# y turned in 32x32 squares and put together through DRAM, in place of TensorE transposes

**Trace summary.** One profiled execution on the slowest core, in us unless ns is written; L12 is line 12 of the kernel. 1 busy time (PEld: TensorE's weight loads), 2 busy tenths in 40 slices (PEclk: granted clock), 3 DMA queues, 4 the chain that ended last, 5 costly groups with the idle time before them and its releaser, 6 DMA issues.

```text
span 989.6 us, 17190 instructions
## 1 busy us (share of the span) xinstructions
PE 973.5 (98%) x6315; PEld 801.1 (81%) x6315; DVE 717.0 (72%) x1968; ACT 381.9 (39%) x660; POOL 474.1 (48%) x478
## 2 busy tenths in 40 slices
PE   6999999999999999999999999999999999999997
PEld 6888898898886666666666679999999999999996
DVE  7878585775569999999999676666666666666655
ACT  6221121111137877778777662222222222222221
POOL 1455564644459999999998711111111111111110
PEclk9999999999999999999999999999999999999999
DMA  9674755467358766665555471332232332222201
GB/s 353 227 268 163 253 202 199 163 199 238 128 186 222 210 192 188 181 174 141 140 153 148 121 241 55 88 86 85 86 86 86 85 86 86 84 74 81 61 22 42
DMA packets 85410, 145.57 MB, mean 147 GB/s; under 512 B 7352, under 2 KB 46928, under 8 KB 82256
## 3 DMA queue, kind: packets, MB, share of 16 engines
q1 hardware_dynamic: 85328, 144.49, 47.6%
HBM read 93.07 MB, written 50.87 MB: 145 GB/s over the span
## 4 chain that ended last, share of the span: by engine, by line
PE 94%; DVE 3%; ACT 1%; issue 1%; DMA 1%; POOL 0%; SPq 0%; POOLq 0%; DVEq 0%
PE bank L1498 21%; PE bank L1500 21%; PE bank L1499 21%; PE bank L1581 8%; PE bank L1603 8%; PE bank L1619 7%; PE bank L1640 2%; PE bank L1646 1%; PE bank L1784 1%; DVE ln_st L1075 1%; PE bank L1589 1%; PE bank L1649 1%; DMA x_first<-x 1%; DVE wf_l L1395 0%; PE bank L1686 0%
## 5 line engine op out<-in xcount | busy, mean ns | idle before, releaser
L1149 DVE CUSTOM_DVE_ANT_0 bank<-bank,row_mask 128x384 f32<-128x384 f32 (+3 forms) x512 | 234.5, 518 | 35.6 <-PE bank L1581 35.4
L732 POOL TENSOR_TENSOR ln_rs<-ln_ve,minus_half 128x1 f32<-128x1 f32 x51 | 53.0, 1038 | 332.3 <-DVE ln_mm L1084 332.3
L948 ACT ACTIVATE prob<-bank 128x512 f32<-128x512 f32 x320 | 172.8, 600 | 24.9 <-PE bank L1603 16.2
L1500 PE MATMUL bank<-wf_l,xt_h 128*128 128x384 f32 (+3 forms) x384 | 130.1, 339 | 0.0
L1498 PE MATMUL bank<-wf_h,xt_h 128*128 128x384 f32 (+3 forms) x384 | 129.8, 338 | 0.2 <-DVE xt_l L1290 0.2
L1499 PE MATMUL bank<-wf_h,xt_l 128*128 128x384 f32 (+3 forms) x384 | 129.6, 338 | 0.0
L1498 PE MATMUL bank<-xt_h,wq_h 128*128 128x512 f32 x304 | 119.0, 391 | 0.0
L1499 PE MATMUL bank<-xt_h,wq_l 128*128 128x512 f32 x304 | 118.5, 390 | 0.0
L1500 PE MATMUL bank<-xt_l,wq_h 128*128 128x512 f32 x304 | 118.4, 389 | 0.0
L1581 PE MATMUL bank<-k_t,q_t 96*128 96x384 f32 (+3 forms) x512 | 118.0, 328 | 0.0
L804 POOL TENSOR_TENSOR key_sum<-key_sum,prob 128x512 f32<-128x512 f32 x92 | 116.6, 1294 | 0.0
(11 more groups left out here) (131 smaller groups left out, 1932.3 us busy)
## 6 DMA issues: line engine op xcount, KB each, us to landing
q_t<-q_scratch SPq DMA_DIRECT2D x32, 768.0 KB, 5.7
q_scratch<-turn_h SPq DMA_DIRECT2D x32, 512.0 KB, 3.9
q_scratch<-turn SPq DMA_DIRECT2D x16, 512.0 KB, 4.5
att_scratch<-att SPq DMA_DIRECT2D x32, 256.0 KB, 3.2
at_raw<-att_scratch SPq DMA_DIRECT2D x16, 512.0 KB, 4.2
x<-x SPq DMA_DIRECT2D x16, 512.0 KB, 4.3
out<-z SPq DMA_DIRECT2D x15, 512.0 KB, 2.9
den_i<-inv_scratch SPq DMA_DIRECT2D x56, 128.0 KB, 5.1
```

Source lines behind the costliest of these rows:

```text
L732: nc.gpsimd.tensor_tensor(ln_rs[j][:], ln_ve[j][:], minus_half[:], ALU.pow).then_inc(count, 1)
L948: nc.scalar.activation(prob[n % 2][:, i, :, :].rearrange("p h q -> p (h q)"), score_bank(n, i)[:], ACT.Exp, scale=INV_SQRT_HD).then_inc(pr ...
L1149: last = nc.vector.tensor_tensor_reduce(out=row, in0=row, in1=row_mask[:, SEQ - w:SEQ], scale=1.0, scalar=LOWEST, op0=ALU.add, op1=ALU.max ...
L1500: return mm(dst, a_h, w_l, start=False, stop=stop, skip_group_check=True)
```

**Timings so far.**

- time, median of 3 runs: 992.06 us (991.23 to 992.15)
- profiled execution, its own time: 991.46 us
- its span: 989.6 us
- TensorE (PE) busy: 973.5 us, 98%
- VectorE (DVE) busy: 717.0 us, 72%
- ScalarE (ACT) busy: 381.9 us, 39%
- GpSimd (POOL) busy: 474.1 us, 48%
- share of the chain that ended last, PE: 94%
- mean granted clock of TensorE: 0.999

**Task.**

```python
x = x + _layernorm(_L0_attn_ref(_layernorm(x), w_qkv, b_qkv, w_o, b_o))
x = x + _layernorm(_L0_ffn_ref(_layernorm(x), gate_w, base_w, base_b, lora_A, lora_B))

# _L0_ffn_ref
gate_logits = jnp.einsum('bsd,ed->bse', x, gate_w)
weights, selected = jax.lax.top_k(gate_logits, K)              # K = 2 of 8 experts
weights = jax.nn.softmax(weights, axis=2)
result = jnp.einsum('bsd,od->bso', x, base_w) + base_b
w_full = jnp.sum(jax.nn.one_hot(selected, E) * weights[..., None], axis=2)
low = jnp.einsum('bsd,erd->ebsr', x, lora_A)
lora_out = jnp.einsum('ebsr,eor,bse->bso', low, lora_B, w_full)
result = result + SCALING * lora_out
```

**Modification.** For tiles 1 to 14, ScalarE writes the normalised x1 with its 32-column squares in another order, VectorE turns each 32x32 square into a buffer that shares its memory with xt2_l, one DMA stores that to DRAM, and four DMAs (32 partitions each) load it back into y in the order in which y is whole and transposed. The conversions to xt2_h and xt2_l then read y instead of two banks. The transpose of the low-rank part of t-1 moves into the output projection, before its chunk 5. VectorE's order changes: the additions of the feed-forward result come before the low part, the next tile's bias addition waits for the low part, and scale_att follows the statistics of y. The feed-forward product waits for the two halves one by one. Tiles 0 and 15 keep the TensorE transposes.

```diff
--- before.py
+++ after.py
@@ -60,6 +60,9 @@
 FIRST = [SCORES.index((kc, kc)) for kc in range(TT)]
 FFN_ORDER = (6, 0, 1, 3, 4, 2, 5, 7)
 SPILL = 256
+SQUARE = 32
+LOW_AT = 5
+SIDES = P // SQUARE
 X1 = 3
 LN = 3
 
@@ -124,6 +127,11 @@
         eng.wait_ge(sem, value)
 
 
+def by_dma(t):
+
+    return 1 <= t < NT - 1
+
+
 def ffn_cols(t):
 
     return LAST_COLS if t == NT - 1 else FFN_COLS
@@ -136,6 +144,7 @@
     att_scratch = nc.dram_tensor("att_scratch", [BATCH, KV, P, SEQ], F32).ap()
     den_scratch = nc.dram_tensor("den_scratch", [BATCH, KV, REP, SEQ], F32).ap()
     stat_scratch = nc.dram_tensor("stat_scratch", [BATCH - 1, 2, SEQ], F32).ap()
+    y_scratch = nc.dram_tensor("y_scratch", [NT, P, D], F32).ap()
     inv_scratch = nc.dram_tensor("inv_scratch", [BATCH, KV, REP, SEQ], F32).ap()
 
     with ExitStack() as ctx:
@@ -269,6 +278,7 @@
         x1 = [m(f"x1_{j}", [P, D]) for j in range(2)] + [x1_last]
         m = Map(sums_at, 2 * D * 4)
         xt2_h = m("xt2_h", [P, KC, P], F32R)
+        turned = Map(m.at)("turned", [P, D])
         xt2_l = m("xt2_l", [P, KC, P], F32R)
         m = Map(v_at, 2 * D * 4)
         at_raw = m("at_raw", [P, KC, P])
@@ -366,6 +376,9 @@
         y_step = sem("y_step")
         y_scale = sem("y_scale")
         y_norm = sem("y_norm")
+        y_turned = sem("y_turned")
+        y_stored = sem("y_stored")
+        y_back = sem("y_back")
         xt2_ps = sem("xt2_ps")
         xt2_hi = sem("xt2_hi")
         xt2_ready = sem("xt2_ready")
@@ -438,6 +451,18 @@
         def shift_bank(n):
 
             return bank[RING_BANK["T", n, 0]]
+
+        def y_squares():
+
+            return y[:].rearrange("p (q j c) -> p j q c", q=SIDES, c=SQUARE)
+
+        def y_back_chunks(h):
+
+            return y[:].rearrange("p (i j t) -> p j i t", i=SIDES, t=SQUARE)[:, 4 * h:4 * h + 4]
+
+        def by_square(tile, h):
+
+            return tile[:, 4 * h:4 * h + 4, :].rearrange("p j (i t) -> p j i t", t=SQUARE)
 
         @block.sync
         def _(sp):
@@ -710,10 +735,24 @@
                 sp.wait_ge(last_added, 1)
                 sp.dma_start(out[t][:, 2 * LAST_PART:D], z[:, 2 * LAST_PART:D]).then_inc(out_stored, 16)
 
+            def store_y(t):
+                sp.wait_ge(y_turned, t)
+                sp.dma_start(y_scratch[t], turned[:]).then_inc(y_stored, 16)
+
+            def load_y(t):
+                sp.wait_ge(y_stored, 16 * t)
+                for q in range(SIDES):
+                    src = y_scratch[t].rearrange("(i c) (q f) -> q c i f", c=SQUARE, q=SIDES)[q]
+                    dst = y[SQUARE * q:SQUARE * q + SQUARE, :].rearrange("c (i f) -> c i f", i=SIDES)
+                    sp.dma_start(dst, src).then_inc(y_back, 16)
+
             for t in range(NT + 1):
                 if 0 < t < NT - 2:
                     load_att(t + 2)
                     load_inverses(t + 2)
+                if by_dma(t):
+                    store_y(t)
+                    load_y(t)
                 if t == 2:
                     store_inverses(BATCH - 1)
                 if t > 0:
@@ -1004,11 +1043,19 @@
 
             def normalise_x1(t):
                 act.wait_ge(y_scale, 4 * t + 4)
-                nc.scalar.activation(y[:], x1[t % X1][:], ACT.Identity, bias=ln_nm[0][:], scale=ln_rs[0][:]
-                                     ).then_inc(y_norm, 1)
+                src, dst = x1[t % X1][:], y[:]
+                if by_dma(t):
+                    src, dst = src.rearrange("p (j q c) -> p j q c", q=SIDES, c=SQUARE), y_squares()
+                nc.scalar.activation(dst, src, ACT.Identity, bias=ln_nm[0][:], scale=ln_rs[0][:]).then_inc(y_norm, 1)
 
             def transposed2(t):
-                act.wait_ge(xt2_ps, t + 1)
+                if by_dma(t):
+                    act.wait_ge(ffn_ps, 3 * t)
+                    act.wait_ge(y_back, 16 * SIDES * t)
+                    for h in range(2):
+                        nc.scalar.copy(by_square(xt2_h, h), y_back_chunks(h)).then_inc(xt2_hi, 1)
+                    return
+                act.wait_ge(xt2_ps, 1 if t == 0 else 2)
                 for h in range(2):
                     nc.scalar.copy(xt2_h[:, 4 * h:4 * h + 4, :].rearrange("p c t -> p (c t)"), bank[2 + h][:]
                                    ).then_inc(xt2_hi, 1)
@@ -1047,13 +1094,11 @@
             split_ffn(6)
             split_ffn(7)
             for t in range(NT + 1):
-                if t == NT - 1:
+                if t > 0:
                     low_to_sbuf(t - 1)
                 if 1 <= t < NT:
                     transposed2(t)
                 if t > 0:
-                    if t != NT - 1:
-                        low_to_sbuf(t - 1)
                     if t < NT:
                         normalise_z(t - 1)
                     else:
@@ -1264,8 +1309,10 @@
 
             def project_bias(t, n):
 
-                if n == 0:
-                    wait(dve, xt2_ps, t)
+                if n == 0 and t == 1:
+                    dve.wait_ge(xt2_ps, 1)
+                elif n == 0 and t > 1:
+                    dve.wait_ge(xt2_ready, 2 * t)
                 dve.wait_ge(o_ps, 2 * t + n + 1)
                 cols = slice(HALF * n, HALF * n + HALF)
                 nc.vector.tensor_tensor(y[:, cols], bank[n][:], bo_row[:, cols], ALU.add).then_inc(y_step, 1)
@@ -1286,11 +1333,20 @@
             def lo2(t, halves=(0, 1)):
                 for h in halves:
                     dve.wait_ge(xt2_hi, 2 * t + h + 1)
+                    if by_dma(t):
+                        nc.vector.tensor_tensor(by_square(xt2_l, h), y_back_chunks(h),
+                                                by_square(xt2_h, h).bitcast(F32), ALU.subtract).then_inc(xt2_ready, 1)
+                        continue
                     part = slice(4 * h, 4 * h + 4)
                     nc.vector.tensor_tensor(
                         xt2_l[:, part, :].rearrange("p c t -> p (c t)"), bank[2 + h][:],
                         xt2_h[:, part, :].rearrange("p c t -> p (c t)").bitcast(F32), ALU.subtract
                         ).then_inc(xt2_ready, 1)
+
+            def turn_y(t):
+                dve.wait_ge(ffn_ps, 3 * t)
+                dve.wait_ge(y_norm, 2 * t + 2)
+                nc.vector.transpose(turned[:], y[:]).then_inc(y_turned, 1)
 
             def gate(t):
 
@@ -1313,6 +1369,8 @@
                 step(nc.vector.tensor_tensor(later[:], later[:], equal[:], ALU.add))
                 dve.wait_ge(gate_step, s + 6)
                 step(nc.vector.tensor_reduce(rank[:], later[:], AX_X, ALU.add))
+                if by_dma(t + 1):
+                    turn_y(t + 1)
                 dve.wait_ge(gate_step, s + 7)
                 dve.wait_ge(gate_exp, t + 1)
                 step(nc.vector.scalar_tensor_tensor(out=gate_w[:], in0=rank[:], scalar=1.5, in1=gate_e[:],
@@ -1348,6 +1406,10 @@
 
                 for b in range(first, 3):
                     ffn_add(t, b)
+                ffn_statistics(t)
+
+            def ffn_statistics(t):
+
                 dve.wait_ge(z_step, 9 * t + 3)
                 statistics(z, 1, z_step, 9 * t + 3)
 
@@ -1461,16 +1523,18 @@
                     last_sum(t - 1)
                     last_residual(t - 1)
                 elif t > 0:
+                    low_lo(t - 1)
+                    for b in range(3):
+                        ffn_add(t - 1, b)
+                    ffn_statistics(t - 1)
                     lo2(t)
-                    low_lo(t - 1)
-                    ffn_sum(t - 1)
                 if t > 0 and t + 1 < NT:
                     project_bias(t + 1, 0)
-                if 0 < t < NT - 2:
-                    scale_att(t + 2)
                 if t + 1 < NT:
                     project_bias(t + 1, 1)
                     y_statistics(t + 1)
+                if 0 < t < NT - 2:
+                    scale_att(t + 2)
                 if t == 0:
                     dve.wait_ge(y_scale, 4 * (t + 1) + 2)
                     scale_att(2)
@@ -1739,12 +1803,14 @@
                 if c == KC - 1:
                     last.then_inc(o_ps, 1)
 
-            def project_out(t, n):
+            def project_out(t, n, low_of=None):
 
                 if n == 0:
                     pe.wait_ge(at_ready, t + 1)
                 wait(pe, y_step, 13 * (t - 1) + n + 1)
                 for c in range(KC):
+                    if c == LOW_AT and low_of is not None:
+                        transpose_low(low_of)
                     project_out_chunk(t, n, c)
 
             def project_first(n, c):
@@ -1786,14 +1852,14 @@
                 last.then_inc(xt2_ps, 1)
 
             def ffn(t, blocks=range(3), chunks=range(KC)):
-                order = range(KC) if t == NT - 1 else FFN_ORDER
+                order = FFN_ORDER if t == 0 else range(KC)
                 for b in blocks:
                     at, w = ffn_cols(t)[b]
                     if 0 in chunks:
                         wait(pe, z_step, 9 * (t - 1) + b + 1)
                     for i in chunks:
```

(7 more changed lines are left out.)

**Estimate beforehand.** TensorE was taken to bound the kernel before and, barely, after the change: 992.1 us less 12.6 us for transposes is 979.5 us, plus 2 us for tiles that miss, likeliest 981.5 us, range 978 to 1002.

**Outcome.** About level: a run takes 0.29% less time than it did.

With the change the kernel takes 989.98 us (median of 20 runs, 987.21 to 992.85) against 992.5 us (20 runs, 991.23 to 994.11) for the kernel before. The ratio is 0.9971, 95% interval 0.9963 to 0.9979: faster by 2.5 us, where 10.6 were forecast (from 992.1 to 981.5). The profiled execution took 989.3 us, its span is 987.6 us.

What follows compares the result with a forecast made beforehand.

Steps and rivals of the forecast that it cites:

- What the transposes are worth: TensorE, between output projection and feed-forward product: removing eight transposes saves 0.9 us a tile, 12.6 us over fourteen tiles.
- the prediction's sum without any waiting: Whole kernel: 992.1 us less 12.6 us for the transposes of fourteen tiles gives 979.5 us.
- What bounds the changed kernel: Tile loop: next y normalised at 782.9, against 783.0 for TensorE at its new period of 25.15 us; it just fits.
- tiles that miss: Tiles whose new path ends too late for TensorE: 2 us added for the whole kernel.
- The store behind the den_i loads: DMA of turned y to DRAM: 2.9 us, plus about 1.5 us behind den_i loads issued until 757.8.
- The layer-norm chain: From the start of the next tile's second addition to a normalised y: 11.8 us, as in the kernel before.
- the turn in 32x32 squares: VectorE pass turning y, likened to two passes of 0.69 us: 1.4 us.
- the loads: DMAs bringing the turned y back from DRAM, after the store: 4.7 us.
- the two halves: After the loads, ahead of the feed-forward product: ScalarE half 0.6 us and VectorE half 0.7 us.
- The strongest way to a slower kernel: Store and loads 3 us over 9.1: loop 28 us, kernel about 1020 us; chance of any slower result 0.26.

**Why the prediction was right in its direction and wrong in its size.**

- **What the transposes are worth** was right. Eight transposes were counted at 0.9 us a tile, 12.6 us in all. Where TensorE doesn't wait, a tile takes 25.14 us instead of 26.04. With the den_i loads (inverse softmax denominators of a later tile, four loads of 128 KB) issued behind the loads of y and nothing else changed, the kernel took 978.72 us against 992.38; the prediction's sum without any waiting was 979.5. It counted 0.9 of a stretch of 0.97 us that also holds 0.10 us of the low-rank transpose, which stays in the kernel. What it costs at its new place wasn't measured by itself.
- **What bounds the changed kernel** was seen and then priced too low. The prediction named the loop: the loads overwrite y, the next tile's additions wait for the low part, and from there the layer norm leads back to the next normalised y. It made the loop 25.0 us, 0.1 us less than TensorE's work on a tile, and added 2 us for tiles that miss. With so little slack every error in a term turns into time, once per tile. The loop was in fact longer than TensorE's work in nine of fourteen tiles, in five by about 0.9 us, in three by 1.1 to 2.0 and in one by 0.5. This is the main cause of the result: of 12.9 us taken from TensorE, 9.7 were given back as TensorE waiting for the low part of y.
- **The store behind the den_i loads** is the term that was mis-sized and that made the loop too long. It was put at 2.9 + 1.5 = 4.4 us, and the 1.5 for the den_i loads ahead of it was not worked out from any row. In the nine waiting tiles it took 5.4 us or more, median 5.5 over all tiles, with four den_i loads issued from about 3 us ahead of it. In the four tiles in which it took 4.4 to 4.6 us, near what was put, TensorE waited 0.1 us or not at all. With the den_i loads left out the store landed after 2.6 us and the kernel took 979.13 us; with them moved behind the loads of y the median was 2.6 us as well and the kernel took 978.72. Either way all the waiting goes. The Trainium skill (DMA: Bandwidth & Descriptors, section "Queues, rings and completion order") says that on each DMA engine the descriptors of one ring are consumed in order; the 2.6 against 5.5 us agree. The two runs don't tell a queue's order from engines shared by all queues, and a store issued from another engine's queue wasn't tried.
- **The layer-norm chain**, from the second bias addition to the normalised y, was taken as 11.8 us, the length it had before, although the change reorders VectorE inside it. Measured it is 12.3 us: scale_att, now behind the statistics, pushes the addition of z and x1 onto GpSimd's one-column operation ln_nm, which goes from 0.19 to 0.70 us. With scale_att moved into VectorE's idle time ahead of the low part, ln_nm took 0.19 us again and the kernel 983.65 us. The Trainium skill (SBUF — State Buffer, section "SBUF: two separate sides") says that a VectorE operation with two inputs in SBUF and a GpSimd operation that reads SBUF exclude each other; the timelines of the two kernels agree, with the GpSimd operation ending 0.05 us after VectorE's.
- **Other terms** were right or too high: the turn in 32x32 squares 1.25 us against 1.4, the loads 4.25 us until ScalarE starts against 4.7, the two halves as put. These 0.6 us hid part of the two misses of 1.1 us (store) and 0.5 us (chain): 25.0 + 1.1 + 0.5 - 0.6 is 26.0 us, the period of the waiting tiles (26.02 to 26.08 in five of the nine). The store's miss decides: with the other three alone the loop would be 24.9 us, shorter than TensorE's 25.14.
- **The strongest way to a slower kernel** was store and loads 3 us longer than the 9.1 put for them, by a slow write to DRAM and by queued packets. Of these the first is refuted by the two runs in which the store landed after 2.6 us. The second is what happened, at a smaller size: in most waiting tiles store and loads took 5.5 + 4.25 = 9.75 us.

**What to carry to other kernels.**

When work moves off the bound engine onto a path with DMAs, look for a loop that the new path closes, here through a buffer that the loads overwrite, and add its links up to a period. If that comes within a few per cent of the engine's own period (here 25.0 against 25.1 us), price the tiles that miss at their full shortfall instead of calling it a fit. For a DMA in such a loop, list what was issued in the microseconds ahead of it: moving four loads with slack behind it was worth 11 us here (989.98 to 978.72), more than four times the gain of the change as made. And when an order on VectorE changes, check which GpSimd operations its two-input passes now fall on (here 0.19 to 0.70 us, once a tile).

**What the runs showed of the hardware that was not expected.**

- The landing of one 512 KB store from SBUF to DRAM depends on the four 128 KB loads just ahead of it: 2.6 us in most tiles without them (up to 3.4), 4.4 to 4.6 us in tiles 6 to 9, and 5.4 to 6.2 us in tiles 1 to 5 and 10 to 13. The store comes 2.8 us behind the issue of the first of these loads in eleven of the thirteen tiles, in tiles 6 to 9 too (3.3 and 3.2 us in tiles 1 and 3), so the distance doesn't tell the two groups apart. Tiles 6 to 9 load den_i of the third sequence, and those loads land a little earlier themselves (median of the four 4.5 to 4.6 us against 4.9 to 5.4). Why is open.
- A GpSimd operation on one column (128x1) went from 0.19 to 0.70 us behind a VectorE addition of two 128x1024 tensors. Another, the power that gives ln_rs, took 0.55 us beside an idle VectorE and 1.46 us under a VectorE product of two such tensors.
- VectorE's transpose in 32x32 squares of a 128x1024 f32 tensor took 1.25 us, hardly more than an addition of that size (1.22 us).
